# Feature gathers, slot additions, duplicate marks and the last layers of an eight-core evaluation kernel

## The chip, the cores and the metric

The kernel runs on the 8 cores of one Trainium2 chip. Each core has its own TensorE (matmuls), VectorE, ScalarE, GpSimd and a SyncE that issues transfers. Every core works on its own 256 rows of the batch and reads the same weights; the cores exchange nothing. The time is the device time of the slowest core in microseconds; the profile calls the engines PE, DVE, ACT, POOL and SP.

## The reference

```
def _one_hot_features(indices):
    feats = jnp.zeros((B, 4476), jnp.float32)
    return feats.at[batch_idx, indices].set(1.0)     # 30 indices a row; repeated ones count once
def transform(idx):
    return jnp.clip(_one_hot_features(idx) @ ft_w.T, -1.0, 1.0)      # ft_w: 512 x 4476
h = jnp.concatenate([transform(white_indices), transform(black_indices)], axis=1)
h = jax.nn.relu(h @ w1.T + b1)      # 512
h = jax.nn.relu(h @ w2.T + b2)      # 256
h = jax.nn.relu(h @ w3.T + b3)      # 128
out = (h @ wo.T + bo).squeeze(-1)   # 2048 rows
```

## The kernel before

A core's 256 rows on two sides make four blocks of 128 rows. **Three blocks are multiplied, one is gathered.** For the three, DVE makes one-hot codes (L350) of the indices in 24 groups, PE multiplies them into counts (`count`, L501, four matmuls a group, in a ring of three groups), and ACT turns each group's counts into a 0/1 matrix `multihot` (`place_multihot`, L448). PE then multiplies the multihot matrix with the 35 feature tiles of 128 features by 512 (L506). To keep float32 accuracy each weight tile is split: `make_high` on ACT (L458) rounds a pair of tiles to `high_part`, `make_low` on DVE (L243) subtracts it and leaves `low_part`, and PE multiplies with both. The weights come from HBM in 22 loads of a pair of tiles (SP, L260) into `stage`, a ring of eight pairs; load p+8 waits until low part p is made. The parts live in a ring of six pairs, whose highs wait for PE.

**The gathered block** needs no matmul: GpSimd fetches, for each of the 30 active indices, one feature row per batch row (`gather`, L281, 128 rows of 2 KB each) into a slot of `sums`. Slots 0 and 1 are kept; the slots 2 to 9 are filled several times. A gather with `again` true adds to what the slot holds as it lands; a plain one overwrites it, so it must wait until DVE has added the slot pair to slots 0 and 1 (`add_slots`, L377). `FILLS` lists these additions, and `ADDED_BEFORE` puts them ahead of numbered low parts on DVE, which runs its instructions in the order written. A repeated index must count once: DVE compares the list `listed` with itself (`mark`, L318 to L326) and points repeats to a row of zeros. `MARKED_COLUMNS` says in which pieces this is done and `MARKED_AFTER` after which groups of codes. The gathers 2 to 9 have a memset between them (`SPACED`).

The order of PE is written out too. `HIGH_BEFORE` puts the first high parts between ACT's copies, `TILES_BEFORE_COUNTS` puts matmuls with the tiles 0 to 5 between the counts, `WARMING` adds matmuls on zeros ahead of them, and `meet_blocks` takes the rest of the tiles 0 to 11 with their high parts. All low parts of these twelve follow, then the tiles 12 to 29, and the last five tiles block by block. As each block ends, DVE clips it (`clip`, L398) and PE turns it over (`turn`, L584); `turn(3)` is the gathered block, whose slots DVE merges and clips first (L414, L416). Then come the layers: layer 1 (L590) in high and low products, layer 2 (L655, L664), layer 3 (L674) and the output (L680), with ACT and DVE reading each result (L487, L438, L490). A "tile" below counts from 0; the low part p covers the tiles 2p and 2p+1.

## Time and profile before

| what | value |
|---|---|
| median of 3 runs | 93.96 us (93.62 to 94.04) |
| profiled execution, its own time | 93.77 us |
| its span, slowest core (6) | 92.0 us |
| spans of the eight cores | 90.9 to 92.0 us |
| PE, PE weight load busy | 94%, 75% |
| DVE, ACT, POOL busy | 73%, 47%, 57% |
| bytes moved, mean rate | 20.28 MB, 220 GB/s |

The span runs from a core's first to its last instruction; 1.77 us of the profiled execution lie around it. Times inside the span are counted from its start. A busy share near 1 says that an engine has something to do, not that this sets the end; the chain of work that ended last tells that. The views are of core 6, the slowest, unless another is named.

### The profile page before, as it was taken

The numbers are of one execution on the slowest core, as the hardware profiler recorded it, in microseconds if no ns is written. First come the engines' busy times: TensorE is split into PE (matmuls) and PEld (weight loads), VectorE is DVE, ScalarE is ACT, GpSimd is POOL, SyncE is SP. The second block draws the span as 40 slices with busy tenths as digits, with TensorE's granted clock in tenths as the row PEclk, the third lists the DMA queues.
The fourth block names the chain that finished last, engine by engine and source line by source line (L and its number), as shares of the span: only waits on it lengthen the run. The fifth ranks groups of instructions, "written<-read, shape, count | busy, mean of one in ns | idle before, by whom it ended". The sixth has DMA issues, their size and how long they took to land.

```text
span 92.0 us, 1314 instructions; the slowest of 8 cores (90.9 to 92.0 us)
## 1 busy us (share of the span) xinstructions
PE 86.5 (94%) x472; PEld 68.8 (75%) x472; DVE 67.1 (73%) x94; ACT 43.1 (47%) x62; POOL 52.8 (57%) x45
## 2 busy tenths in 40 slices
PE   3997969999999999999999999999999997999981
PEld 1354737767678888888888888888887996999960
DVE  0559999998999618967719381699189899999520
ACT  3223988998994058764323444400007820206252
POOL 7406999999998888888878828057808000000000
PEclk9999995799999999999999999999999999999999
DMA  1789999999977999999999999999972616000000
GB/s 14 153 187 274 312 303 290 315 313 330 328 193 189 322 299 259 297 292 302 295 305 297 304 298 332 284 326 331 304 235 43 192 30 255 0 0 0 0 7 0
DMA packets 7216, 20.28 MB, mean 220 GB/s; under 512 B 1336, under 2 KB 1833, under 8 KB 7209
## 3 DMA queue, kind: packets, MB, share of 16 engines
q1 hardware_dynamic: 4162, 12.18, 41.8%
q0 software_dynamic: 2912, 7.87, 32.5%
q10 hardware_dynamic: 135, 0.13, 0.4%
q8 instruction: 4, 0.07, 0.3%
q14 instruction: 3, 0.02, 0.1%
HBM read 20.18 MB, written 0.00 MB: 219 GB/s over the span
## 4 chain that ended last, share of the span: by engine, by line
PE 76%; DVE 13%; DMA 5%; issue 1%; SPq 1%; ACT 1%; ACTq 0%; DVEq 0%
PE banks L506 53%; PE banks L501 9%; PE banks L590 7%; DMA listed<-gather_indices_dram 5%; DVE sums L377 4%; DVE high_hot L350 3%; DVE low_hot L350 3%; PE banks L664 2%; PE banks L584 2%; PE banks L655 1%; PE banks L674 1%; DVE sums L414 1%; DVE repeated L324 1%; DVE marks L318 1%; DVE marks L322 0%
## 5 line engine op out<-in xcount | busy, mean ns | idle before, releaser
L281 POOL DMA_INDIRECT sums<-feature_rows_dram,rows_wanted x29 | 42.3, 1460 | 14.0 <-issue 9.5
L506 PE MATMUL banks<-high_part,multihot 128*128 128x512 f32 x105 | 33.7, 413 | 0.0
L458 ACT ACTIVATE high_part<-stage 128x1024 fp32r<-128x1024 f32 (+1 forms) x22 | 22.5, 1039 | 17.5 <-PE banks L506 17.5
L506 PE MATMUL banks<-low_part,multihot 128*128 128x512 f32 x105 | 29.3, 389 | 0.0
L243 DVE TENSOR_TENSOR low_part<-stage,high_part 128x1024 fp32r<-128x1024 f32 (+1 forms) x22 | 25.6, 1197 | 3.2 <-ACT high_part L458 2.6
L506 PEld LDWEIGHTS banks<-high_part,multihot 128*128 128x128 f32 x105 | 20.1, 193 | 4.1 <-ACT multihot L448 0.6
L506 PEld LDWEIGHTS banks<-low_part,multihot 128*128 128x128 f32 x105 | 19.7, 188 | 4.0
L377 DVE TENSOR_TENSOR sums<-sums 128x1024 f32<-128x1024 f32 x10 | 12.2, 1222 | 8.6 <-DMA sums<-feature_rows_dram,rows_wanted 8.6
L448 ACT ACTIVATE multihot<-banks 128x560 fp32r<-128x560 f32 x24 | 14.0, 644 | 6.3 <-PE banks L501 6.1
L501 PE MATMUL banks<-high_hot,low_hot 120*128 120x140 f16 x96 | 15.5, 306 | 1.4 <-DVE low_hot L350 1.0
L501 PEld LDWEIGHTS banks<-high_hot,low_hot 120*128 120x128 f16 x96 | 9.7, 123 | 6.8 <-issue 4.0
L350 DVE TENSOR_TENSOR high_hot<-codes,high 120x1120 f16<-120x1120 f16 (+1 forms) x13 | 9.0, 693 | 0.6 <-PE banks L501 0.4
L476 ACT ACTIVATE hidden_high<-banks 128x512 fp32r<-128x512 f32 x4 | 2.4, 598 | 14.2 <-PE banks L584 14.2
L524 PE MATMUL banks<-zeros 128*128 128x512 f16 x18 | 7.3, 536 | 1.4 <-POOL zeros L286 1.4
L350 DVE TENSOR_TENSOR low_hot<-codes,low 120x1024 f16<-120x1024 f16 (+1 forms) x13 | 8.3, 642 | 0.0
L487 ACT ACTIVATE stage<-banks,bias 128x256 f32<-128x256 f32 (+1 forms) x8 | 3.1, 419 | 7.6 <-PE banks L590 4.8
L300 POOL MEMSET spacer<- 128x800 f16 x8 | 6.3, 782 | 0.0
L590 PE MATMUL banks<-hidden_high,low_part 128*128 128x256 f32 x32 | 5.9, 286 | 0.0
L590 PE MATMUL banks<-hidden_high,high_part 128*128 128x256 f32 x32 | 5.6, 283 | 0.0
L590 PE MATMUL banks<-hidden_low,high_part 128*128 128x256 f32 x32 | 5.5, 279 | 0.0
L524 PEld LDWEIGHTS banks<-zeros 128*128 128x128 f16 x18 | 2.2, 129 | 3.9 <-issue 2.2
L590 PEld LDWEIGHTS banks<-hidden_high,low_part 128*128 128x128 f32 x32 | 4.6, 188 | 0.2 <-DVE low_part L243 0.2
(41 smaller groups left out, 47.1 us busy)
## 6 DMA issues: line engine op xcount, KB each, us to landing
stage<-weight_tiles_dram SPq DMA_DIRECT2D x21, 512.0 KB, 12.4
w_sb<-w_dram SPq DMA_DIRECT2D x1, 512.0 KB, 3.6
sums<-feature_rows_dram,rows_wanted POOLq DMA_INDIRECT x29, 9.7
stage<-weight_tiles_dram SPq DMA_DIRECT2D x1, 256.0 KB, 16.3
codes<-codes_dram ACTq DMA_DIRECT2D x1, 131.2 KB, 2.7
w_sb<-w_dram SPq DMA_DIRECT2D x1, 128.0 KB, 3.8
codes<-codes_dram SPq DMA_DIRECT2D x1, 120.0 KB, 2.6
identity<-identity_dram SPq DMA_DIRECT2D x1, 64.0 KB
```

Source lines behind the costliest of these rows:

```text
L243: return engine.tensor_tensor(low_part[:, in_ring(pair, RING), :], stage[:, in_ring(pair, STAGE_RING), :], high_part[:, in_ring(pair, RING ...
L281: nc.gpsimd.indirect_dma_start(out=sums[:, slot, :], out_offset=None, in_=feature_rows, in_offset=bass.IndirectOffsetOnAxis(ap=rows[:, num ...
L300: nc.gpsimd.memset(spacer[:, :], 0.0).then_inc(spacer_steps, 1)
L350: last = nc.vector.tensor_tensor(hot[:, slots, :, :], table.unsqueeze(1).to_broadcast(shape), wanted[:, quads].rearrange("p (g q) -> p g q ...
L377: nc.vector.tensor_tensor(sums[:, 0:KEPT, :], sums[:, 0:KEPT, :], sums[:, slot:slot + 2, :], ALU.add).then_inc(slots_added, 1)
L448: nc.scalar.activation(multihot[:, :, g * GROUP_COLUMNS:(g + 1) * GROUP_COLUMNS].rearrange("p h (q b) -> p h q b", b=QUAD), count_ring[:, ...
L458: nc.scalar.activation(high_part[:, in_ring(pair, RING), :], stage[:, in_ring(pair, STAGE_RING), :], ACT.Copy).then_inc(high_made, 1)
L487: nc.scalar.activation(to, source, ACT.Relu, bias=bias[:, column:column + 1]).then_inc(layer_read, 1)
L501: last = nc.tensor.matmul(count_ring[:, g % COUNT_RING, q, 0:COUNTS], low_hot[:, g % HOT_RING, :, q], high_hot[:, g % HOT_RING, :, q], sta ...
L506: return nc.tensor.matmul(transform[:, b, :], multihot[:, tile, b * TILE:(b + 1) * TILE], part[:, tile % RING, :], start=tile == FIRST_TIL ...
L524: nc.tensor.matmul(transform[:, 0, :], zeros[:, 0:TILE], zeros[:, :], start=True, stop=True)
L590: last = nc.tensor.matmul(layer1[:, t, 0:ROWS], part[:, tile % RING, t * TILE:(t + 1) * TILE], hidden[:, side, m, :], stop=final, start=si ...
```

## The change

It has seven parts. (1) The gathers 10 to 13, which added into the slots 2 to 5, are plain; 14 to 17 still add. (2) So there are 12 slot additions, not 10. Two stand ahead of the first low part, and the rest are spread over later places; none is left after the third clip. (3) The marks are made in two pieces, of 10 and 20 columns (before: 4, 12 and 14); the second follows the last codes. (4) Three high parts stand between ACT's copies (before: four), three matmuls with tiles 0 to 2 stand between the counts of the third block (before: six), and the tiles 6 and 7 follow the last copy in all blocks. (5) One more matmul on zeros. (6) `listed` is loaded from ACT's queue behind the codes, not from SP's. (7) The second half of layer 3's and the output's reading goes from ACT to DVE.

```diff
-GATHER_PLAN += [(KEPT + slot, True) for slot in range(SLOTS)]
+GATHER_PLAN += [(KEPT + slot, slot >= SLOTS // 2) for slot in range(SLOTS)]
...
-            found.append((slot, sum(GATHER_PLAN[n][0] == slot for n in range(end)), number))
-    return found
+            into = [n for n in range(end) if GATHER_PLAN[n][0] == slot]
+            found.append((into[-1], (slot, len(into), number)))
+    return [fill for _, fill in sorted(found)]
...
-HIGH_BEFORE = {4: 0, 9: 1, 12: 2, 18: 3}
+HIGH_BEFORE = {4: 0, 9: 1, 13: 2}
-ADDED_BEFORE = {11: 1, 13: 1, 15: 1, 16: 1}
+ADDED_BEFORE = {0: 2, 9: 1, 11: 1, 13: 1, 14: 1, 15: 1, 16: 1}
-TILES_BEFORE_COUNTS = [[1, 1, 0, 1, 1, 0, 1, 1], [1, 1, 1, 0, 1, 1, 1]]
+TILES_BEFORE_COUNTS = [[1, 1, 0, 1, 1, 0, 1, 1], [1, 0, 1, 0, 1, 0, 0]]
-WARMING = {0: 10, 1: 1, 2: 4, 4: 1, 6: 1, 8: 1}
+WARMING = {0: 10, 1: 1, 2: 5, 4: 1, 6: 1, 8: 1}
-MARKED_COLUMNS = [(0, 4), (4, 16), (16, 30)]
+MARKED_COLUMNS = [(0, 10), (10, 30)]
-MARKED_AFTER = {2: 0, 8: 1, 24: 2}
+MARKED_AFTER = {2: 0, 24: 1}
...
             sp.dma_start(low_codes, code_table[:, COUNTS:COUNTS + TILE, :]).then_inc(low_codes_loaded, 16)
-            sp.dma_start(listed[:, :], gather_indices).then_inc(listed_loaded, 16)
...
-            sp.wait_ge(layer_read, H1 // TILE + 3 * HALVES)
+            sp.wait_ge(layer_read, H1 // TILE + HALVES + 2)
+            sp.wait_ge(scores_made_dve, 1)
...
-            add_slots(4)
+            add_slots(8)
             make_low(EARLY_PAIRS - 1)
+            add_slots(9)
             clip(0)
-            add_slots(5)
+            add_slots(10)
             clip(1)
-            add_slots(6)
+            add_slots(11)
             make_hidden0_low(0)
             make_hidden0_low(1)
             clip(2)
-            for fill in range(7, len(FILLS)):
-                add_slots(fill)
...
+            dve.wait_ge(layer_done, (H1 + H2) // TILE + HALVES)
+            nc.vector.tensor_scalar(hidden3[:, halves[1]], layer3[1], bias[:, (H1 + H2) // TILE:(H1 + H2) // TILE + 1],
+                                    0.0, ALU.add, ALU.max).then_inc(hidden3_made_dve, 1)
+            dve.wait_ge(layer_done, (H1 + H2) // TILE + 2 * HALVES)
+            nc.vector.tensor_scalar(scores[:, halves[1]], last_sums[1], bias_out[:, :], None, ALU.add)\
+                .then_inc(scores_made_dve, 1)
...
             act.dma_start(high_codes, code_table[:, 0:COUNTS, :]).then_inc(high_codes_loaded, 16)
+            act.dma_start(listed[:, :], gather_indices).then_inc(listed_loaded, 16)
...
             meet_high(1, FIRST_TILES)
-            meet_blocks(SECOND_TILES, (0, 1))
             pe.wait_ge(multihot_ready, GROUPS)
             meet_blocks(FIRST_TILES, (2,))
-            meet_blocks(SECOND_TILES, (2,))
+            meet_blocks(SECOND_TILES, range(len(BLOCKS)))
```

On DVE, behind the last one-hot codes, stand the marks, the low parts (`low_part`) and the slot additions (`sums`), first before and then in the changed kernel:

```order
L318 TENSOR_TENSOR marks<-listed 128x420
L322 TENSOR_TENSOR marks<-marks,later 128x420
L324 TENSOR_REDUCE repeated<-marks 128x14
L326 TENSOR_TENSOR rows_wanted<-repeated,listed 128x14
L243 TENSOR_TENSOR low_part<-stage,high_part 128x1024 x11
L377 TENSOR_TENSOR sums<-sums 128x1024
L243 TENSOR_TENSOR low_part<-stage,high_part 128x1024 x2
```

```order
L321 TENSOR_TENSOR marks<-listed 128x600
L325 TENSOR_TENSOR marks<-marks,later 128x600
L327 TENSOR_REDUCE repeated<-marks 128x20
L329 TENSOR_TENSOR rows_wanted<-repeated,listed 128x20
L380 TENSOR_TENSOR sums<-sums 128x1024 x2
L246 TENSOR_TENSOR low_part<-stage,high_part 128x1024 x9
L380 TENSOR_TENSOR sums<-sums 128x1024
L246 TENSOR_TENSOR low_part<-stage,high_part 128x1024 x2
```

Two additions moved ahead of low part 0, and the third stands before low part 9, where the first stood before low part 11.

Also on DVE, from the low parts 15 to 17 to the merge of the gathered block (the two last `sums` rows, 128x512), before and then changed:

```order
L243 TENSOR_TENSOR low_part<-stage,high_part 128x1024 x2
L377 TENSOR_TENSOR sums<-sums 128x1024
L243 TENSOR_TENSOR low_part<-stage,high_part 128x1024
L398 TENSOR_SCALAR clipped<-banks 128x512
L377 TENSOR_TENSOR sums<-sums 128x1024
L398 TENSOR_SCALAR clipped<-banks 128x512
L377 TENSOR_TENSOR sums<-sums 128x1024
L391 TENSOR_TENSOR hidden_low<-banks,hidden_high 128x4x128 x2
L398 TENSOR_SCALAR clipped<-banks 128x512
L377 TENSOR_TENSOR sums<-sums 128x1024 x3
L414 TENSOR_TENSOR sums<-sums 128x512
L416 TENSOR_SCALAR sums<-sums 128x512
```

```order
L246 TENSOR_TENSOR low_part<-stage,high_part 128x1024 x2
L380 TENSOR_TENSOR sums<-sums 128x1024
L246 TENSOR_TENSOR low_part<-stage,high_part 128x1024
L380 TENSOR_TENSOR sums<-sums 128x1024
L401 TENSOR_SCALAR clipped<-banks 128x512
L380 TENSOR_TENSOR sums<-sums 128x1024
L401 TENSOR_SCALAR clipped<-banks 128x512
L380 TENSOR_TENSOR sums<-sums 128x1024
L394 TENSOR_TENSOR hidden_low<-banks,hidden_high 128x4x128 x2
L401 TENSOR_SCALAR clipped<-banks 128x512
L416 TENSOR_TENSOR sums<-sums 128x512
L418 TENSOR_SCALAR sums<-sums 128x512
```

The three additions behind the third clip are gone from there, and one new one stands ahead of the first clip.

On PE, the end of the counts (L501, L509 changed) and the matmuls with high parts (L506, L514 changed) that follow:

```order
L501 MATMUL banks<-high_hot,low_hot 128x140 x8
L506 MATMUL banks<-high_part,multihot 128x512
L501 MATMUL banks<-high_hot,low_hot 128x140 x4
L506 MATMUL banks<-high_part,multihot 128x512
L501 MATMUL banks<-high_hot,low_hot 128x140 x4
L506 MATMUL banks<-high_part,multihot 128x512
L501 MATMUL banks<-high_hot,low_hot 128x140 x4
L506 MATMUL banks<-high_part,multihot 128x512 x24
```

```order
L509 MATMUL banks<-high_hot,low_hot 128x140 x8
L514 MATMUL banks<-high_part,multihot 128x512
L509 MATMUL banks<-high_hot,low_hot 128x140 x8
L514 MATMUL banks<-high_part,multihot 128x512
L509 MATMUL banks<-high_hot,low_hot 128x140 x12
L514 MATMUL banks<-high_part,multihot 128x512 x27
```

Three of the matmuls with high parts moved from between the counts to behind them.

## Rows read from the trace of the kernel before

**Rows 1.** Spans and mean granted clock of two cores.

```profile
core 2: 90.9 us, clock 1.000
core 6: 92.0 us, clock 0.981
```

**Rows 2.** Chain that ended last: start us, us, what.

```profile
1.72 4.74 DMA listed<-gather_indices_dram
...
26.04 42.71 PE banks L506 x188
```

**Rows 3.** PE timeline, head: start us, us, engine line, operation, count, idle before.

```profile
13.49 0.68 PE L501 MATMUL banks<-high_hot,low_hot 120*128 120x140 f16 x4 [0.53 <-DVE low_hot L350]
...
20.54 0.50 PE L506 MATMUL banks<-high_part,multihot 128*128 128x512 f32 x1
...
31.41 8.32 PE L506 MATMUL banks<-low_part,multihot 128*128 128x512 f32 x36
```

**Rows 4.** ACT timeline, head.

```profile
14.20 0.64 ACT L448 ACTIVATE multihot<-banks 128x560 fp32r<-128x560 f32 x1 [0.70 <-PE banks L501]
...
22.14 1.05 ACT L458 ACTIVATE high_part<-stage 128x1024 fp32r<-128x1024 f32 x1
```

**Rows 5.** DVE timeline, head: marks of 4x4, 12x16 and 14x30, low parts.

```profile
10.94 0.35 DVE L318 TENSOR_TENSOR marks<-listed 128x192 f16<-128x192 int32 x1
...
12.10 0.73 DVE L350 TENSOR_TENSOR high_hot<-codes,high 120x1120 f16<-120x1120 f16 x1
...
22.86 0.59 DVE L318 TENSOR_TENSOR marks<-listed 128x420 f16<-128x420 int32 x1
...
24.61 6.90 DVE L243 TENSOR_TENSOR low_part<-stage,high_part 128x1024 fp32r<-128x1024 f32 x6
```

**Rows 6.** PE timeline, tail.

```profile
68.59 0.60 PE L584 MATMUL banks<-identity,clipped 128*128 128x128 f32 x4
...
69.53 0.66 PE L584 MATMUL banks<-identity,clipped 128*128 128x128 f32 x4
...
77.64 0.66 PE L584 MATMUL banks<-identity,sums 128*128 128x128 f32 x4 [0.51 <-DVE sums L416]
...
79.35 1.10 PE L590 MATMUL banks<-hidden_high,high_part 128*128 128x256 f32 x8
```

**Rows 7.** DVE timeline, tail.

```profile
66.52 0.69 DVE L398 TENSOR_SCALAR clipped<-banks 128x512 f32<-128x512 f32 x1 [1.94 <-PE banks L506]
...
72.66 3.73 DVE L377 TENSOR_TENSOR sums<-sums 128x1024 f32<-128x1024 f32 x3
```

**Rows 8.** `sums` on POOL: gathers 8, 10, 17 and 21, each with its landing.

```profile
L281 POOL DMA_INDIRECT sums<-feature_rows_dram,rows_wanted x1: 952/952/952, 24.1 to 24.1; - x1
...
DMA to landing us min/median/max: 5.4/5.4/5.4
...
L281 POOL DMA_INDIRECT sums<-feature_rows_dram,rows_wanted x1: 2597/2597/2597, 28.1 to 28.1; - x1
...
DMA to landing us min/median/max: 10.7/10.7/10.7
...
L281 POOL DMA_INDIRECT sums<-feature_rows_dram,rows_wanted x1: 1967/1967/1967, 44.9 to 44.9; - x1
...
DMA to landing us min/median/max: 13.4/13.4/13.4
...
L281 POOL DMA_INDIRECT sums<-feature_rows_dram,rows_wanted x1: 946/946/946, 52.6 to 52.6; - x1
...
DMA to landing us min/median/max: 12.8/12.8/12.8
```

**Rows 9.** Who waited for whom, core 2: total us, times, longest.

```profile
DVE sums L377 <- DMA sums<-feature_rows_dram,rows_wanted: 1.1, 1, 1.1
```

**Rows 10.** ACT timeline, end.

```profile
89.05 0.62 ACT L487 ACTIVATE stage<-banks,bias 128x128 f32<-128x128 f32 x2 [0.83 <-PE banks L674]
89.89 0.61 ACT L490 ACTIVATE scores<-banks,bias_out 1x128 f32<-1x128 f32 x2 [0.21 <-PE banks L680]
```

More of the change, by code:

```diff
@@ L218, in nnue_kernel @@
         hidden2_made_dve = sem("hidden2_made_dve")
+        hidden3_made_dve = sem("hidden3_made_dve")
+        scores_made_dve = sem("scores_made_dve")
         stored = sem("stored")
@@ L385, in _ @@
                 make_low(pair)
-            assert fill == 4
+            assert fill == 8
             def make_hidden0_low(i):
@@ L482, in _ @@
             outputs += [(H1 // TILE, H1 // TILE + 1, layer2[0][:, half], hidden2[:, 0, half]) for half in halves]
-            outputs += [((H1 + H2) // TILE, (H1 + H2) // TILE + h + 1, layer3[h], hidden3[:, half])
-                        for h, half in enumerate(halves)]
+            outputs += [((H1 + H2) // TILE, (H1 + H2) // TILE + 1, layer3[0], hidden3[:, halves[0]])]
             for column, done, source, to in outputs:
@@ L487, in _ @@
                 nc.scalar.activation(to, source, ACT.Relu, bias=bias[:, column:column + 1]).then_inc(layer_read, 1)
-            for h, half in enumerate(halves):
-                act.wait_ge(layer_done, (H1 + H2) // TILE + HALVES + h + 1)
-                nc.scalar.activation(scores[:, half], last_sums[h], ACT.Identity, bias=bias_out[:, :])\
-                    .then_inc(layer_read, 1)
+            act.wait_ge(layer_done, (H1 + H2) // TILE + HALVES + 1)
+            nc.scalar.activation(scores[:, halves[0]], last_sums[0], ACT.Identity, bias=bias_out[:, :])\
+                .then_inc(layer_read, 1)
         @block.tensor
@@ L678, in _ @@
             for h, half in enumerate(halves):
-                pe.wait_ge(layer_read, inputs + HALVES + h + 1)
+                if h == 0:
+                    pe.wait_ge(layer_read, inputs + HALVES + 1)
+                else:
+                    pe.wait_ge(hidden3_made_dve, 1)
                 nc.tensor.matmul(last_sums[h], bias[:, 7:8], hidden3[:, half], start=True, stop=True)\
```

## The prediction

> **What bounds the kernel now.** I read the cores first [rows 1]: core 6 is the slowest at 92.0 us, core 2 ends at 90.9 us. Both run the same program, so something early differs between them. The chain that ended last shows it: on core 6 it begins with the load of `listed`, which lands at 6.46 us [rows 2], while DVE was free for its marks at about 5.5. Then the chain lies on PE: from 26.04 us one unbroken run of 188 matmuls of 0.227 us each [rows 2]. The timelines of the head say what sets the start of that run. PE waited 0.53 us for codes at 13.49 [rows 3], ACT was 0.70 us idle at 14.20 [rows 4], and then ACT alone paces everything up to PE's first matmul of the second block at 20.54: eight copies of 0.53 us and two high parts of 0.95 us, 6.15 us, from 14.20 to 20.35. In the tail PE has one stall: `turn(3)` at 77.64 waits for DVE [rows 6], which runs three additions from 72.66 [rows 7], a merge and a clip. Two places can thus shorten the kernel, the head up to 20.5 and the stall at 77; between them only a new stall can change anything.
>
> **The head.** DVE loses the marks of 12 columns, which took from 10.94 to 12.10 us: 1.16 us less [rows 5]. The first piece grows from 16 to 100 elements; between the operations of 16 and of 192 elements each of three operations grows by 0.09 to 0.18 us, half of which is 0.21 us in all. So the codes of the groups 8 and on are ready 0.95 us earlier. PE cannot follow so far: count 7 waits for ACT's ring as before, and count 8 stands right behind it and one matmul on zeros, at about 12.8 to 13.0 instead of 13.49 [rows 3]. ACT's 6.15 us chain starts 0.5 to 0.7 us earlier, with the 0.21 us of the longer first piece against it. I take **-0.5 us** (bounds -0.3 and -0.7). The fourth high part goes from between the copies at 22.14 us [rows 4] to behind them, which frees ACT by 0.95 us there, while PE now must wait for the last copy with 24 matmuls still to do, where 20 were left before. The last count ends at PE's time 20.54 + 7 counts of 0.52 us + 3 matmuls = 24.9, three matmuls (0.68 us) cover ACT's last copy (0.64 us), so the wait is about zero, and PE's work between 20.54 and 31.41 [rows 3] is the same. The matmul on zeros, 0.2 us, stands where PE waits for codes. Both are nothing; if the cover fails, a few tenths.
>
> `listed` is issued from ACT's queue at about 1.5 us, 0.2 earlier than on SP's, and the weights behind it start 0.4 us earlier too. Bounds: if it lands before 5.5, core 6 gains 0.95 us; if the weights now hold it up, it can lose as much. I take **-0.2 us**, the shift of the issue, since nothing else is certain.
>
> A rule bears on this. The Trainium skill, page "DMA: Bandwidth & Descriptors", section "Queues, rings and completion order", says that each DMA engine takes turns between the queue rows that have work. By that, a list in ACT's own row need not stand in a row with SP's weights, and would land early on each core; the sum would be lower by 0.75 us. The row of 4.74 us for 15 KB [rows 2] shows only that the present place is slow.
>
> **The first low part.** Before, DVE began it at 24.61 [rows 5]. Now the marks have 600 elements, not 420: by the slope from 192 elements (1.16 us) to 420 (22.86 to 24.61, 1.75 us) 0.47 us more. Two additions of 1.14 us follow. The second needs gather 5, which was issued at 17.7 and landed at 26.4 by the same view as [rows 8]. So low part 0 is made at about 28.8 instead of 25.8. PE wants it at 31.41 - 0.7 = 30.7 and then a pair each 1.36 us, where DVE makes one each 1.14 us (6.90 us for six) [rows 5]. Cover 1.9 us; nothing is lost. Weight load 8 is issued 3 us later for the same reason; PE wants its tile 16 only at about 44, so this costs nothing either, but it leaves the transfer engines to the gathers for a while.
>
> **The tail.** The three additions after `clip(2)` go. Merge and clip then end at 72.66 + 0.73 + 0.44 = 73.8 instead of 77.6. PE was free at 76.98 (the eight matmuls before it take 0.117 us each), so 77.64 - 76.98 = 0.66 us go. Behind the turn, PE took from 77.64 to 79.35, 1.71 us [rows 6], for work of 0.36 + 0.93 = 1.29 us, because low part 19 came only after the merge; it moves up with it, 0.42 us. Together **-1.08 us**, with no end that gives less unless DVE is late for another reason. What is late next: nothing on DVE; `turn(3)` is then followed by ACT's reading within 0.7 us, covered by eight matmuls. Bounds -0.66 and -1.08.
>
> **The end.** Two readings of 128 columns of layer 3 take ACT 0.62 us, two of the output 0.61 us [rows 10]. The second of each starts 0.27 us behind the first, but its matmul ends 0.24 us behind the first one's too. On DVE it begins about 0.05 us earlier in each stage and takes about as long: **-0.1 us** (bounds 0 and -0.3).
>
> **The gathers and DVE's order.** This is where a gain can be given back. Before, the addition of the gathers 18 and 19 was the last before `clip(0)` with low part 18. Now four pairs of gathers must land before `clip(0)`. On core 6 gather 21 landed at 52.6 + 12.8 = 65.4 us, gather 17 at 44.9 + 13.4 = 58.3, gather 10 at 28.1 + 10.7 = 38.8, gather 8 at 24.1 + 5.4 = 29.5 [rows 8]. The adding ones came 19.5/7 = 2.79 us apart, the plain ones 7.1/4 = 1.78 us. Four made plain save 4 x 1.0 = **4.0 us** of landing time. Gathers 9 and 10 took 9.3 us together, 3.7 us more than two at 2.79, while six weight loads stood in the other queue; those come 3 us later now, and I take a third of the excess, 1.3 us. Gather 21 lands at 65.4 - 5.3 = 60.1 us (bounds: 62.9 if only the engines' time saved counts, 58.4).
> Behind it DVE has the addition, low parts 16 and 17, an addition, low part 18, an addition (6 x 1.14) and `clip(0)` (0.60): it ends at 60.1 + 7.4 = 67.5. PE wants the second clip at 69.53 - 0.7 = 68.8 [rows 6], and between the two clips lie an addition and a clip, 1.75 us, so the first must end at 67.1. The stall is **+0.4 us** on core 6 (0 to 2.8). On core 2 the additions waited only 1.1 us in all for gathers [rows 9], since its gathers are issued some 4.5 us earlier; there it is nothing.
> The Trainium skill, page "Collectives: The Full Stack", section "The bandwidth ceiling: the fold count and why AG ≠ RS ≠ AR", says that an add in a transfer costs by its second source read. By that a plain gather takes half an adding one's time, 4 x 1.4 = 5.6 us saved, and the stall is gone; here [rows 8] it is nearer two thirds.
>
> **The sum.** On core 6: 93.77 - 0.5 - 0.2 - 1.08 - 0.1 + 0.4 = 92.29 us for an execution like the profiled one; the median of the runs is 0.19 us above it, so 93.96 - 1.48 = **92.5 us**. Core 2 would end at 90.9 - 0.5 - 1.08 - 0.1 = 89.2, so it doesn't decide.
>
> **The rivals.** (a) `listed` lands before 5.5 us on every core. Then core 6 is like core 2 and its gathers too: 92.5 - 0.75 - 0.4 = 91.3 us. For it: four of the eight cores show it already without the change. Against: nothing proves that ACT's queue is served better. (b) DVE's order takes back the gain, the rival on the other side. If gather 21 lands only 2.5 us earlier, at 62.9, low parts 16 and 17 are late too, PE stalls 1.0 us there, then 1.5 us at `turn(0)` and 0.9 us at `turn(1)`: 3.4 us instead of 0.4, which gives 95.5 us; a landing at 61.4 gives 94.1, the point from which it is slower than now. For it: each of the six additions after low part 8 waits in order with low parts behind it. Against: the later weight loads. (c) The head gives nothing, because ACT's chain or the wait for the last copy takes the 0.5 us: 93.0 us. (d) The stall on `turn(3)` was covered by nothing else, but a late gather 29 takes its place: before, it was issued at 70.36 behind an addition that stood after `clip(0)`; now that addition stands before low part 16, so this is as good as excluded.
>
> **How the numbers follow.** The forecast and its neighbours without a stall or with up to 1 us: 0.50. (a) 0.27. (c) 0.08. (b) 0.15, of which 0.05 end between 93.5 and 94.4. The range reaches from (a), 91.2, to the start of (b), 94.1; beyond lie under 0.2. A measurement of this kernel can tell about 0.5% (0.47 us) from no change: below 93.49 is faster, 0.82; within 0.5% 0.08; slower 0.10.
>
> **What would show it.** In the changed profile: PE's first matmul of the second block at about 20.0 on core 6; low part 0 begun at about 27.6; no PE wait at `turn(3)`, 1.3 us from there to the next high products; DVE's waits for gathers before the low parts 14 to 16 and a PE wait at `turn(0)` and `turn(1)` only where a core's `listed` landed late. The prediction is wrong if PE waits for a low part between 31 and 64 us, if `listed` lands after 7 us, or if gather 21 lands after 61.4.

## The result, and the profile after

The changed kernel takes **99.29 us** (median of 4 runs, 98.52 to 99.69) against 93.79 us (93.46 to 94.04) on the same chip: a ratio of 1.058, with a 95% interval of 1.050 to 1.066. I had forecast 92.5 us and a range up to 94.1. Medians below are over all executions of a kernel and ratios over those outside the chip's slower state, so that differences between kernels are taken from the ratios. The profiled execution took 99.12 us. Its cores:

```profile
core 0: 94.7 us, clock 1.000
...
core 3: 97.4 us, clock 0.965
core 4: 94.3 us, clock 1.000
...
core 6: 95.9 us, clock 0.964
```

Every core is slower than the slowest before, so this is no matter of one late list: core 2, for which the prediction had reckoned with 89.2 us, takes 95.6. Three readings of the changed kernel's core 6 follow, the core that the prediction was worked out on; its list came as late as before (first marks at 6.43 us, 6.48 before). The first is PE's timeline (start us, us, engine line, operation, count, idle before), in the place of [rows 3, 6]:

```profile
31.43 1.75 PE L514 MATMUL banks<-low_part,multihot 128*128 128x512 f32 x7
...
71.46 0.66 PE L591 MATMUL banks<-identity,clipped 128*128 128x128 f32 x4 [2.69 <-DVE clipped L401]
...
73.27 1.12 PE L591 MATMUL banks<-identity,clipped 128*128 128x128 f32 x4 [0.60 <-DVE clipped L401]
...
75.04 0.63 PE L514 MATMUL banks<-high_part,multihot 128*128 128x512 f32 x1
75.47 0.54 PE L514 MATMUL banks<-low_part,multihot 128*128 128x512 f32 x1
75.84 0.39 PE L514 MATMUL banks<-high_part,multihot 128*128 128x512 f32 x1
...
79.58 0.60 PE L591 MATMUL banks<-identity,clipped 128*128 128x128 f32 x4
...
81.89 0.60 PE L591 MATMUL banks<-identity,sums 128*128 128x128 f32 x4
```

PE begins the low parts where it did (31.41 in [rows 3]), so the head gave nothing. Then it waits 2.69 us at `turn(0)` and 0.60 us at `turn(1)`, for DVE's clips, where it waited for neither before. `turn(3)` waits no more, as forecast. And there is a second loss that I had not priced: behind `turn(1)` matmuls begin each 0.43 us (75.04 to 75.47), where 0.23 us is the rule; from 75.84 on they have their pace again. Set against the times of before, with core 3, the slowest, beside it:

| stretch, us | core 6 before | after | core 3 before | after |
|---|---|---|---|---|
| first low part starts | 31.41 | 31.43 | 31.21 | 30.65 |
| from there to `turn(0)` | 37.18 | 40.03 | 37.17 | 40.29 |
| `turn(0)` to `turn(1)` | 0.94 | 1.81 | 0.95 | 2.23 |
| `turn(1)` to `turn(2)` | 5.13 | 6.31 | 5.16 | 7.81 |
| `turn(2)` to `turn(3)` | 2.98 | 2.31 | 2.98 | 2.31 |
| `turn(3)` to the output's store | 12.89 | 12.53 | 12.89 | 12.54 |
| the output's store is issued | 90.53 | 94.42 | 90.36 | 95.83 |

Core 3 loses 3.12 us up to `turn(0)`, of which 2.28 are the wait there and the rest lies behind low parts that came late, 1.28 us up to `turn(1)` (1.10 of wait), and 2.65 us by slow matmuls behind it, and gets back 0.56 + 0.67 + 0.35 us: +5.47. The second reading is DVE's timeline of the tail, in the place of [rows 7]:

```profile
65.84 1.23 DVE L380 TENSOR_TENSOR sums<-sums 128x1024 f32<-128x1024 f32 x1
66.98 1.22 DVE L246 TENSOR_TENSOR low_part<-stage,high_part 128x1024 fp32r<-128x1024 f32 x1
69.58 1.23 DVE L380 TENSOR_TENSOR sums<-sums 128x1024 f32<-128x1024 f32 x1 [1.37 <-DMA sums<-feature_rows_dram,rows_wanted]
70.72 0.68 DVE L401 TENSOR_SCALAR clipped<-banks 128x512 f32<-128x512 f32 x1
71.39 1.23 DVE L380 TENSOR_TENSOR sums<-sums 128x1024 f32<-128x1024 f32 x1
72.53 0.68 DVE L401 TENSOR_SCALAR clipped<-banks 128x512 f32<-128x512 f32 x1
```

Both clips stand behind an addition. The one at 69.58 is addition 9, of the gathers 24 and 25, and it waits 1.37 us for the transfer; `clip(0)` stands right behind it and cannot be done before 71.3. Without that wait PE would still have waited 1.3 us of its 2.69, since low parts, additions and clip stand in a row behind addition 7 (62.30 us), which waited for gather 21. On the other seven cores addition 7 itself waits 0.86 to 2.29 us for its transfer, addition 9 at most 0.97. On core 0 no addition behind addition 7 waits for a transfer, and PE still loses 4.25 us up to `turn(0)`, first at a low part. DVE, then PE there:

```profile
63.94 1.23 DVE L380 TENSOR_TENSOR sums<-sums 128x1024 f32<-128x1024 f32 x1 [2.01 <-DMA sums<-feature_rows_dram,rows_wanted]
...
69.62 1.22 DVE L380 TENSOR_TENSOR sums<-sums 128x1024 f32<-128x1024 f32 x1
...
66.35 0.50 PE L514 MATMUL banks<-low_part,multihot 128*128 128x512 f32 x1 [2.35 <-DVE low_part L246]
```

The third reading gives, on core 6 again, the gathers 21 and 25 and their landings, to be held against gather 21 in [rows 8]:

```profile
L284 POOL DMA_INDIRECT sums<-feature_rows_dram,rows_wanted x1: 946/946/946, 48.9 to 48.9; - x1
...
DMA to landing us min/median/max: 13.2/13.2/13.2
...
L284 POOL DMA_INDIRECT sums<-feature_rows_dram,rows_wanted x1: 948/948/948, 58.7 to 58.7; - x1
...
DMA to landing us min/median/max: 10.7/10.7/10.7
```

Gather 21 landed at 62.1 us (65.4 before), gather 25 at 69.4. Before, gather 25 was issued at 63.0 and landed 5.2 us later:

```profile
L281 POOL DMA_INDIRECT sums<-feature_rows_dram,rows_wanted x1: 1221/1221/1221, 63.0 to 63.0; - x1
...
DMA to landing us min/median/max: 5.2/5.2/5.2
```

That is 68.2 us: the gather on which `clip(0)` now hangs came **1.2 us later** than before, although four of the gathers ahead of it do less work. The landings in a row, core 6: gather 10 at 32.5 (38.8), 17 at 55.2 (58.3), 21 at 62.1 (65.4), 23 at 65.7 (66.9), 25 at 69.4 (68.2). The gain is made early and eaten up late.

That is the core whose list came late. Where the list is early (first marks at 5.37 us), there is no gain at gather 21 at all: core 7 before, then core 5 of the changed kernel.

```profile
L281 POOL DMA_INDIRECT sums<-feature_rows_dram,rows_wanted x1: 942/942/942, 48.5 to 48.5; - x1
...
DMA to landing us min/median/max: 12.3/12.3/12.3
...
L284 POOL DMA_INDIRECT sums<-feature_rows_dram,rows_wanted x1: 1069/1069/1069, 46.5 to 46.5; - x1
...
DMA to landing us min/median/max: 14.5/14.5/14.5
```

Gather 21 landed at 60.8 and at 61.0 us, gather 25 at 66.4 and at 68.5. And on these cores PE is ready for `turn(0)` a microsecond earlier than on core 6.

### The profile page after: what moved, and what is told of

It reads as the page before. It is cut to its first block, busy times and chain, and to the rows that moved or that the text cites. A ratio compares the mean times of both kernels' runs of the same rounds, so it can differ in the third digit from the quotient of the medians.

```text
span 97.4 us, 1316 instructions; the slowest of 8 cores (94.3 to 97.4 us)
## 1 busy us (share of the span) xinstructions
PE 89.2 (92%) x473; PEld 71.0 (73%) x473; DVE 70.1 (72%) x94; ACT 42.8 (44%) x60; POOL 47.8 (49%) x45
## 3 DMA queue, kind: packets, MB, share of 16 engines
q0 software_dynamic: 2656, 7.87, 28.6%
## 4 chain that ended last, share of the span: by engine, by line
PE 31%; DMA 24%; POOL 13%; issue 10%; DVE 10%; ACT 10%; POOLq 0%; DVEq 0%
DMA sums<-feature_rows_dram,rows_wanted 24%; PE banks L597 12%; POOL sums L284 12%; ACT multihot L458 6%; PE banks L532 6%; PE banks L514 4%; DVE sums L380 4%; ACT high_part L468 3%; PE banks L509 2%; PE banks L591 2%; PE banks L671 2%; DVE high_hot L353 2%; DVE low_hot L353 1%; PE banks L662 1%; PE banks L681 1%
## 5 line engine op out<-in xcount | busy, mean ns | idle before, releaser
L284 POOL DMA_INDIRECT sums<-feature_rows_dram,rows_wanted x29 | 37.6, 1297 | 16.5 <-DVE sums L380 10.4
L514 PE MATMUL banks<-high_part,multihot 128*128 128x512 f32 x105 | 33.4, 412 | 0.6 <-ACT high_part L468 0.4
L514 PE MATMUL banks<-low_part,multihot 128*128 128x512 f32 x105 | 30.5, 400 | 0.2 <-DVE low_part L246 0.2
L514 PEld LDWEIGHTS banks<-high_part,multihot 128*128 128x128 f32 x105 | 20.3, 195 | 5.6 <-ACT high_part L468 0.7
L514 PEld LDWEIGHTS banks<-low_part,multihot 128*128 128x128 f32 x105 | 20.3, 193 | 5.1 <-DVE low_part L246 1.0
L380 DVE TENSOR_TENSOR sums<-sums 128x1024 f32<-128x1024 f32 x12 | 14.7, 1224 | 11.6 <-DMA sums<-feature_rows_dram,rows_wanted 11.5
L509 PE MATMUL banks<-high_hot,low_hot 120*128 120x140 f16 x96 | 15.0, 306 | 0.3 <-ACT multihot L458 0.3
L509 PEld LDWEIGHTS banks<-high_hot,low_hot 120*128 120x128 f16 x96 | 10.2, 120 | 4.1 <-issue 2.1
L597 PE MATMUL banks<-hidden_high,high_part 128*128 128x256 f32 x32 | 6.3, 311 | 0.0
L597 PEld LDWEIGHTS banks<-hidden_high,high_part 128*128 128x128 f32 x32 | 5.4, 222 | 0.2
L591 PE MATMUL banks<-identity,clipped 128*128 128x128 f32 x12 | 2.4, 331 | 3.4 <-DVE clipped L401 3.4
```

The source lines that it names most:

```text
L284: nc.gpsimd.indirect_dma_start(out=sums[:, slot, :], out_offset=None, in_=feature_rows, in_offset=bass.IndirectOffsetOnAxis(ap=rows[:, num ...
L380: nc.vector.tensor_tensor(sums[:, 0:KEPT, :], sums[:, 0:KEPT, :], sums[:, slot:slot + 2, :], ALU.add).then_inc(slots_added, 1)
L509: last = nc.tensor.matmul(count_ring[:, g % COUNT_RING, q, 0:COUNTS], low_hot[:, g % HOT_RING, :, q], high_hot[:, g % HOT_RING, :, q], sta ...
L514: return nc.tensor.matmul(transform[:, b, :], multihot[:, tile, b * TILE:(b + 1) * TILE], part[:, tile % RING, :], start=tile == FIRST_TIL ...
L591: last = nc.tensor.transpose(turned[i % 2][:, m * TILE:(m + 1) * TILE], source[:, m * TILE:(m + 1) * TILE], identity[:, :])
L597: last = nc.tensor.matmul(layer1[:, t, 0:ROWS], part[:, tile % RING, t * TILE:(t + 1) * TILE], hidden[:, side, m, :], stop=final, start=si ...
```

## Why the gathers came no earlier

The transfer engines are shared with the weight loads. This section reads how their time was spent, and what delays the last gathers is argued from it, not shown. Stretches of core 6, first before, then after (busy time of each engine, granted clock, DMA share, GB/s):

```profile
26.00:28.00 2.00, 2.00 (x10) 1.50 (x9) 2.00 (x2) 1.92 (x3) 1.79 (x1) 1.00 0.68 175
...
30.00:66.00 36.00, 36.00 (x160) 29.83 (x160) 22.85 (x20) 13.81 (x13) 26.57 (x18) 1.00 1.04 303
66.00:72.00 6.00, 6.00 (x33) 4.85 (x32) 4.84 (x6) 2.37 (x4) 2.78 (x3) 1.00 0.54 169
```

```profile
26.00:28.00 2.00, 2.00 (x9) 1.66 (x10) 1.97 (x3) 2.00 (x3) 1.70 (x2) 1.00 0.26 80
...
30.00:66.00 36.00, 36.00 (x161) 29.80 (x160) 26.10 (x23) 13.80 (x13) 24.96 (x18) 1.00 1.01 296
66.00:72.00 6.00, 3.31 (x18) 2.50 (x17) 4.63 (x5) 0.00 (x0) 1.58 (x2) 1.00 0.75 266
```

Two things are to be seen. From 26 to 28 us the engines have half as much to do as before: weight load 8 waits for low part 0, which stands behind the two added additions, and is issued at 28.8 us, not 25.9. From 30 to 66 us they are full in both kernels and move no more per microsecond, 296 GB/s against 303. Behind 66 us the rate is 266 against 169. By these rows, with 178 GB/s against 215 from 28 to 30 us, 0.26 MB are put off before 30 us and 0.25 MB more up to 66, and 0.58 MB more are moved behind it. The last weight load is late with them, first before, then after:

```profile
L260 SPq DMA_DIRECT2D stage<-weight_tiles_dram x1: 328/328/328, 50.3 to 50.3; - x1
...
DMA to landing us min/median/max: 16.3/16.3/16.3
```

```profile
L262 SPq DMA_DIRECT2D stage<-weight_tiles_dram x1: 327/327/327, 52.3 to 52.3; - x1
...
DMA to landing us min/median/max: 19.3/19.3/19.3
```

It landed at 71.6 us, not 66.6, right among the gathers 22 to 29. ACT now waits for weights too (core 6, who waited for whom: total us, times, longest), which core 6 did not before:

```profile
ACT high_part L468 <- DMA stage<-weight_tiles_dram: 18.0, 9, 2.7
...
DVE sums L380 <- DMA sums<-feature_rows_dram,rows_wanted: 9.0, 7, 2.9
POOL sums L284 <- DVE sums L380: 6.8, 3, 2.9
```

The last two rows are a loop: a gather is issued when DVE has added its slot's pair, and DVE's next addition waits for a landing.

The first hole is not enough to explain the late end, though. In the kernel before with nothing but a delay ahead of low part 0 (tried below; core 6, marks at 5.37 us) load 8 goes out at 27.7 us, yet the last load lands at 66.1 and gather 25 at 66.8, as before on core 7. So it takes something more of the change to make the last gathers late, and which part that is stays open.

How much a plain gather saves can be read directly from the queue of the gathers (packets, MB, share of 16 engines over the span), core 6 before and after:

```profile
q0 software_dynamic: 2912, 7.87, 32.5%
```

```profile
q0 software_dynamic: 2656, 7.87, 28.6%
```

32.5% of 92.0 us are 29.9 us, 28.6% of 95.9 us are 27.4: four gathers made plain save **2.5 us** of the engines' time, 0.6 us each. I had taken 1.0 each from the spacing of landings, which holds the weight loads' time as well. This share fell on all eight cores, by 3.1 to 4.7 points. The bytes are the same, the packets 64 fewer for each gather made plain. By these sums a plain gather takes 0.83 us and an adding one 1.45, 1.7 times as much. The Trainium skill, page "Collectives: The Full Stack", section "The bandwidth ceiling: the fold count and why AG ≠ RS ≠ AR", puts an add's cost down to its second source read; this case agrees in kind and comes out a little below two times.

## The experiments

**Which part of the change is it?** The first kernel is the one before with the gathers and the additions of the change, and nothing else.

```diff
-GATHER_PLAN += [(KEPT + slot, True) for slot in range(SLOTS)]
+GATHER_PLAN += [(KEPT + slot, slot >= SLOTS // 2) for slot in range(SLOTS)]
...
-ADDED_BEFORE = {11: 1, 13: 1, 15: 1, 16: 1}
+ADDED_BEFORE = {0: 2, 9: 1, 11: 1, 13: 1, 14: 1, 15: 1, 16: 1}
...
+            add_slots(8)
             make_low(EARLY_PAIRS - 1)
+            add_slots(9)
             clip(0)
...
```

> The kernel before with the four plain gathers and the 12 additions in their new places, nothing else. Theory: nearly the whole loss is here, 98 to 100 us. Rival: the head or its sum with the gathers costs, and this ends below 95 us.

Measured: 98.65 us, ratio 1.038 (1.029 to 1.046), with waits at `turn(0)` of 0.35 to 2.83 us and the lower clock on five of eight cores. By the ratios that is 3.8 of the change's 5.8%.

The second is the changed kernel with the gathers, the additions and the tail's order of before.

```diff
-GATHER_PLAN += [(KEPT + slot, slot >= SLOTS // 2) for slot in range(SLOTS)]
+GATHER_PLAN += [(KEPT + slot, True) for slot in range(SLOTS)]
...
-ADDED_BEFORE = {0: 2, 9: 1, 11: 1, 13: 1, 14: 1, 15: 1, 16: 1}
+ADDED_BEFORE = {11: 1, 13: 1, 15: 1, 16: 1}
...
```

> The changed kernel with the gathers and the additions of before: only the marks, the high parts, the matmul on zeros, the list's queue and the split of the last readings are changed. Theory: this part gives the head's 0.5 us and the end's 0.1 us, about 93.2 us against 93.8. Rival (the new head or the list's queue is what costs): above 95 us.

Measured: 94.02 us, ratio 1.000 (0.995 to 1.004). So there is no loss without the gathers and additions, and the marks, highs, list and end by themselves are worth nothing. The profile says why the head is; PE's timeline on core 6:

```profile
17.79 0.50 PE L515 MATMUL banks<-high_part,multihot 128*128 128x512 f32 x1 [0.41 <-ACT high_part L469]
...
30.46 1.75 PE L515 MATMUL banks<-low_part,multihot 128*128 128x512 f32 x7
```

The first matmul that uses high part 2 waits 0.41 us: the change moved this high part from ahead of copy 12 to ahead of copy 13, while PE's order wants its tile as early as before. The same wait stands in the changed kernel (core 5: 0.41 us, core 3: 0.40 us).

**Is it the place of the clips?** Two kernels are the changed one, with additions moved behind the clips.

```diff
             add_slots(8)
             make_low(EARLY_PAIRS - 1)
-            add_slots(9)
             clip(0)
-            add_slots(10)
+            add_slots(9)
             clip(1)
-            add_slots(11)
             make_hidden0_low(0)
             make_hidden0_low(1)
             clip(2)
+            add_slots(10)
+            add_slots(11)
```

> The changed kernel with one thing moved: additions 8 to 11 stand as before the change, 8 before low part 18, 9 behind the first clip, 10 and 11 behind the third. Theory (the additions of late gathers hold the clips, PE stalls at the turns, then its clock falls): the stalls at turn(0) and turn(1) and the low clock behind them go, some 6 us of span; about 93 us in all, with a stall at turn(3) back. Rival (the idle stretch of the transfer engines at 26 to 30 us sets the end whatever the order on DVE): stays above 97 us, with the wait at turn(3).

Measured: 95.55 us, ratio 1.008 (1.003 to 1.013). With one addition fewer ahead of `clip(0)` it takes, by the ratios, some 4.7 us less than the changed kernel. PE still waits at `turn(1)` on all eight cores, on seven of them 0.60 to 0.72 us, on core 6 for 1.67 us, where the clip stands behind gather 25:

```profile
71.54 0.66 PE L591 MATMUL banks<-identity,clipped 128*128 128x128 f32 x4 [1.67 <-DVE clipped L401]
```

The other goes one addition further.

```diff
-            add_slots(8)
             make_low(EARLY_PAIRS - 1)
-            add_slots(9)
             clip(0)
-            add_slots(10)
+            add_slots(8)
             clip(1)
-            add_slots(11)
+            add_slots(9)
             make_hidden0_low(0)
             make_hidden0_low(1)
             clip(2)
+            add_slots(10)
+            add_slots(11)
```

> The changed kernel with its twelve additions, but in the tail the order of before: low part 18, first clip, addition 8, second clip, addition 9, the two hidden low parts, third clip, additions 10 and 11. Theory (an addition of late gathers ahead of a clip is the loss): no wait at turn(0) and at most a few tenths at turn(1) and none at turn(3), where the run with additions 8 and 9 ahead of the clips still lost 1 to 3 us; about 93.3 us, level with before. Rival (low parts 16 and 17 behind addition 7, or the transfers): still above 94.5 us.

Measured: 93.59 us, ratio 0.996 (0.993 to 1.000): all of the loss is gone, with the four plain gathers and the early additions still there. PE waits at no turn on any core. Its gathers are no earlier: gather 25 lands at 69.9 us on core 6, later than in the changed kernel, and costs 0.3 us there (`turn(1)` to `turn(2)` takes 5.47 us, not 5.13) and on core 2, and nothing elsewhere, since the first clip behind it is the third one. Core 7, the slowest, has the one wait for DVE that is left, for a low part behind the gathers:

```profile
65.26 0.50 PE L514 MATMUL banks<-low_part,multihot 128*128 128x512 f32 x1 [0.71 <-DVE low_part L246]
```

**What is the slow pace behind the turns?** PE is kept busy while it waits.

```diff
             def turn(i):
+                for _ in range((10, 5, 0, 0)[i]):
+                    nc.tensor.matmul(banks[:, BANKS - 1, :], zeros[:, 0:TILE], zeros[:, :], start=True, stop=True)
```

> The changed kernel with ten matmuls on zeros ahead of turn(0) and five ahead of turn(1), into a bank that nothing uses then, so that PE has work while it waits for DVE's clips (2.3 and 1.1 us of wait on core 3). Theory (the stalls themselves lower the clock, and the clock's price comes on top of them): every core shows a granted clock of 1.0 behind turn(1), the time from turn(1) to turn(2) is 5.13 us on all cores as on core 4, and the kernel takes about 2 us less than the changed one, 97 us. Rival (the clock falls for another reason, as it did on three cores in the head before the change): the clock and the time stay.

Measured: 97.46 us, ratio to before 1.037 (1.030 to 1.044), which is about 2 us less than the changed kernel. In the profiled execution no core falls below a mean clock of 0.998, and `turn(1)` to `turn(2)` takes 5.11 to 5.16 us on all eight. In the changed kernel the stretch from 74 to 80 us reads thus on core 4 and on core 6 (PE busy first, PEclk is the third number from the end):

```profile
74.00:80.00 6.00, 6.00 (x48) 5.79 (x47) 4.59 (x7) 3.08 (x5) 0.00 (x0) 1.00 0.27 101
```

```profile
74.00:80.00 6.00, 6.00 (x39) 5.50 (x37) 4.50 (x7) 3.01 (x4) 0.00 (x0) 0.85 0.36 112
```

So the granted clock was at its lower level, 1.2 GHz, for a part of that stretch on core 6, and on four more cores (1, 3, 5, 7); PE had idled at both turns before. On core 2 it fell earlier, behind the wait of 1.83 us for a low part: matmuls begin each 0.43 us from 66.4 to 69.4 us. On cores 0 and 4 PE idled at both turns too and kept its clock. With matmuls in place of the idle time the clock stays at 2.4 GHz. The waits themselves are still there, filled with zeros (core 1):

```profile
68.94 2.33 PE L582 MATMUL banks<-zeros 128*128 128x512 f16 x10
71.11 0.60 PE L593 MATMUL banks<-identity,clipped 128*128 128x128 f32 x4
...
72.02 1.25 PE L582 MATMUL banks<-zeros 128*128 128x512 f16 x5
73.11 0.60 PE L593 MATMUL banks<-identity,clipped 128*128 128x128 f32 x4
```

**What do the early additions do?** First the changed kernel with its two early additions three low parts later, so that loads 8 to 10 go out sooner.

```diff
-ADDED_BEFORE = {0: 2, 9: 1, 11: 1, 13: 1, 14: 1, 15: 1, 16: 1}
+ADDED_BEFORE = {3: 2, 9: 1, 11: 1, 13: 1, 14: 1, 15: 1, 16: 1}
```

> The changed kernel with its first two additions behind low part 2, not ahead of low part 0, so that the weight loads 8 to 10 are issued some 2.4 us earlier and the gathers 10 and on about 3 us later. Theory (the order before the clips costs): no better than the changed kernel by more than 1 us, maybe worse, since gathers 20 to 25 land later; 98.5 to 101 us. Rival (the delay of the weight loads costs): the loss goes, below 96 us.

Measured: 97.9 us, ratio 1.041 (1.032 to 1.049), some 1.6 us less than the changed kernel. The waits did not shrink: PE waits 0.87 to 2.13 us for a low part on all eight cores, 1.2 to 1.4 us at `turn(0)` on six, and up to `turn(1)` it has lost 4.5 us against the kernel before (mean of the cores; 4.2 in the changed kernel). What came back lies behind: `turn(1)` to `turn(2)` takes 5.12 to 5.16 us on seven cores, where the changed kernel took 6.3 to 7.8 on five. So moving the two additions gives nothing at the turns, and the gain is the clock's. Then the kernel before with such a delay alone: four additions on DVE, whose result nobody reads, ahead of low part 0, so that load 8 goes out late.

```diff
+            wait_loaded(dve, 0)
+            for number in range(4):
+                if number: dve.wait_ge(delayed, number)
+                nc.vector.tensor_tensor(clipped[0][:, :], stage[:, 0, :], stage[:, 1, :], ALU.add).then_inc(delayed, 1)
+            dve.wait_ge(delayed, 4)
```

> The kernel before with four additions of 128x512 on DVE ahead of low part 0, which nobody needs: they hold low part 0, and with it the weight loads 8 to 13, back by some 2.6 us, as the two moved additions do. Theory (cover in front of the low parts and of the loads): the time stays within 0.3 us of before, though the transfer engines idle more at 26 to 30 us and the gathers 20 to 25 land later. Rival (this delay is a large part of the loss): over 1.5 us slower than before.

Measured: 95.24 us, ratio 1.014 (1.010 to 1.019). The first low part starts where it did (30.26 us on core 4), but `turn(3)` waits up to 1.38 us, on core 5:

```profile
79.05 0.66 PE L590 MATMUL banks<-identity,sums 128*128 128x128 f32 x4 [1.38 <-DVE sums L422]
```

So a delay like this is not free, which the prediction had taken. But it brings no wait at `turn(0)` or `turn(1)` on any core, and where the list was early (cores 4 and 6) the span is 90.9 us as before. How much of the 1.3 us is the loads' stays open: in this execution the list was also later than usual on cores 1 and 5 (marks at 6.72 and 7.05 us), which makes every gather late.

**Does the order need plain gathers?** The kernel before, its eight adding gathers kept, with additions moved ahead of the clips: two of them, then one.

```diff
             make_low(EARLY_PAIRS - 1)
+            add_slots(5)
+            add_slots(6)
             clip(0)
-            add_slots(5)
+            add_slots(7)
             clip(1)
-            add_slots(6)
+            add_slots(8)
             make_hidden0_low(0)
             make_hidden0_low(1)
             clip(2)
-            for fill in range(7, len(FILLS)):
-                add_slots(fill)
+            add_slots(9)
```

> The kernel before, all eight adding gathers kept, with additions 5 and 6 ahead of the first clip, 7 and 8 ahead of the next two steps and one behind the third clip. Gathers 22 and 23 land at 66.9 us there, so addition 6 ends at 68.1 and the first clip at 68.7, where PE wants it at 67.1. Theory (the order on DVE holds the clips, whatever the kind of gather): waits of 1 to 2 us at turn(0) and turn(1), about 95.5 us. Rival (it takes the plain gathers and the late loads): level with the run that moved one addition, 93.6.

Measured: 94.27 us, ratio 1.003 (1.000 to 1.006). The wait at `turn(3)` is gone and 1.0 us with it; waits at `turn(0)` or `turn(1)` on five cores take it back, though not the 95.5 us expected; here core 4:

```profile
69.30 0.66 PE L585 MATMUL banks<-identity,clipped 128*128 128x128 f32 x4 [0.54 <-DVE clipped L398]
...
71.03 0.66 PE L585 MATMUL banks<-identity,clipped 128*128 128x128 f32 x4 [0.61 <-DVE clipped L398]
```

```diff
             make_low(EARLY_PAIRS - 1)
+            add_slots(5)
             clip(0)
-            add_slots(5)
+            add_slots(6)
             clip(1)
-            add_slots(6)
+            add_slots(7)
             make_hidden0_low(0)
             make_hidden0_low(1)
             clip(2)
-            for fill in range(7, len(FILLS)):
-                add_slots(fill)
+            add_slots(8)
+            add_slots(9)
```

> The kernel before with only the tail's additions moved up: addition 5 (gathers 20 and 21, landed at 65.3 us) ahead of the first clip, 6 and 7 behind the first and the second, so that two stand behind the third clip, not three. All eight adding gathers stay. Theory: the wait at turn(3) goes with 1.0 us, a wait of up to 0.4 us at turn(0) comes on cores with late gathers; about 93.0 us against 93.9. Rival: the clips are held as in the changed kernel and nothing is gained, 93.9 or more.

Measured: 93.59 us, ratio 0.995 (0.992 to 0.998). With one addition moved PE waits for no clip at the first two turns; two behind `clip(2)` do little harm (0.22 us at `turn(3)` on core 1, whose marks began at 6.64 us). That is the tail's gain of the change, without a plain gather. In a row, by the last gather that must have landed before each clip:

| kernel | plain 10 to 13 | ahead of `clip(0)` | ahead of `clip(1)` | ratio |
|---|---|---|---|---|
| before | no | 19 | 21 | 1 |
| one addition moved | no | 21 | 23 | 0.995 |
| changed, two fewer ahead of `clip(0)` | yes | 21 | 23 | 0.996 |
| two additions moved | no | 23 | 25 | 1.003 |
| changed, one fewer | yes | 23 | 25 | 1.008 |
| changed | yes | 25 | 27 | 1.058 |

The time follows the two columns in the middle, and up to 23 and 25 there it makes no difference that shows whether the gathers add or overwrite. Two things are left untested: the changed kernel's own order (25 and 27) with adding gathers, and why the last step costs 5% where the one before cost 1.

**What is left for the head?** The changed kernel with the tail mended as above, high part 2 back ahead of copy 12, and one matmul on zeros fewer; then the same head and end with the adding gathers and the one moved addition.

```diff
-HIGH_BEFORE = {4: 0, 9: 1, 13: 2}
+HIGH_BEFORE = {4: 0, 9: 1, 12: 2}
-WARMING = {0: 10, 1: 1, 2: 5, 4: 1, 6: 1, 8: 1}
+WARMING = {0: 10, 1: 1, 2: 4, 4: 1, 6: 1, 8: 1}
```

> The changed kernel, its four plain gathers included, with the tail's additions in the order of before, high part 2 ahead of copy 12 and four matmuls on zeros. Theory: the head's 0.4 us comes on top of what the tail's order alone gave; about 93.2 us, below the kernel before by 0.8%. Rival (plain gathers cost by themselves): no better than 93.6 and clearly behind the run that keeps the eight adding gathers with the same head.

Measured: 93.36 us, ratio 0.993 (0.990 to 0.995). PE on core 0, its marks at 5.37 us:

```profile
29.78 8.32 PE L514 MATMUL banks<-low_part,multihot 128*128 128x512 f32 x36
```

On the cores whose marks began at 5.37 us this stood at 30.25 and 30.29 us before, and at 30.06, 30.07 and 30.65 in the changed kernel (cores 5, 0 and 3). The head so mended is worth 0.5 us at this point, as the change itself was not. In the kernel's time only 0.3% of it shows (0.993 against 0.996 with the change's head, two intervals that overlap): PE waits 0.20 to 0.69 us for a low part on four cores.

The other kernel is this one, with the gathers of before and the tail's order of the one moved addition.

```diff
-GATHER_PLAN += [(KEPT + slot, slot >= SLOTS // 2) for slot in range(SLOTS)]
+GATHER_PLAN += [(KEPT + slot, True) for slot in range(SLOTS)]
...
-ADDED_BEFORE = {0: 2, 9: 1, 11: 1, 13: 1, 14: 1, 15: 1, 16: 1}
+ADDED_BEFORE = {11: 1, 13: 1, 15: 1, 16: 1}
...
```

> The same tail, with the change's head (two pieces of marks, three high parts between the copies, list on ACT's queue, last readings split), but high part 2 ahead of copy 12 as before and four matmuls on zeros, not five. Theory: tile 4's matmul no longer waits 0.4 us for high part 2, and the head gives up to 0.4 us; about 92.7 us. Rival: the head gives nothing, level with the run that has the tail's order alone.

Measured: 93.37 us against 93.95 of the kernel before on that chip, 0.6% less by the medians. The ratio given for it, 0.977 (0.971 to 0.983), compares only three of its twelve executions, those near its fastest one of 91.62 us, so I don't take it for the gain; the rest lie between 93.09 and 94.76 us. By the medians this and the kernel above are the fastest here, 0.6 to 0.7% below the kernel before; the interval of the one above (0.990 to 0.995) lies below 1. No run tells them apart.

## Why the prediction was wrong, step by step

- **The gathers and DVE's order: the step that failed.** It said +0.4 us on core 6; the waits at the turns came to 3.3 us there, and core 3 lost 4.4 us up to `turn(1)`. It had four faults. The saving was mis-sized: 5.3 us on gather 21, of which 3.3 came on core 6, since the engines' time saved is 2.5 us, not 4.0. It called the other cores free (core 2: "nothing"): on core 5, with the list as early as on core 7 before, gather 21 landed at 61.0 us against 60.8, no saving at all, and core 2 lost 5.7 us up to `turn(1)`. It looked at gather 21 alone, and took the gathers 22 to 25 for present, though the change puts their additions ahead of `clip(0)` too. PE is ready for `turn(0)` at 68.59 us [rows 6], so gather 25 had to land by 68.59 - 0.60 - 1.14 = 66.8 us; on core 6 it landed at 68.2 even before, and this is 1.37 us of the wait. And it counted on the late weight loads for a lasting help: gather 10 came 6.3 us earlier, gather 21 3.3, and the gathers 25 to 27 landed 1.2 to 1.7 us later than before.
- **The clock: a term left out.** Stalls of this length were priced as waits alone. On six of eight cores they were followed by matmuls at the lower clock, 2.65 us on core 3. Keeping PE busy gave about 2 us of the kernel's time back.
- **The rival that came true** was (b), DVE's order taking back the gain, by its place and its sign. It gave 95.5 us at its worst and had a chance of 0.15, since the later weight loads were held against it. Its saving of 2.5 us was the engines' time that came out, and it had the low parts late, as they were on cores 0, 2 and 3. Even its worst end lacked the clock's part and gather 25.
- **The head: wrong in size.** -0.5 us forecast. On the three cores with equally early marks 0.2 us came twice and 0.4 were lost once, on those with late ones nothing (31.05 and 31.41 before, 31.48 and 31.43 after). I had followed ACT's chain only as a sum; the high part that the change put one copy later was the one that PE needed first. With it back in place the 0.5 us are there.
- **`listed`: nothing.** The marks began between 5.37 and 6.71 us on the eight cores, 5.37 to 6.48 before, and still late on core 6. Rival (a), that ACT's queue makes the list early everywhere, did not come; for it the prediction counted four cores with an early list before, while three began their marks below 5.5 us (5.37, 5.37 and 5.41). The Trainium skill, page "DMA: Bandwidth & Descriptors", section "Queues, rings and completion order", lets each engine take turns between queue rows; here a row of its own did not make 15 KB land sooner. What makes it late on some cores stays open.
- **The tail: right.** `turn(2)` to `turn(3)` took 2.31 us in place of 2.98, and 0.36 us more went behind it: 1.03 us, against 1.08.
- **The end: nothing.** From layer 3's first matmul to the store 2.44 us on core 3, 2.43 before; -0.1 had been taken.
- **The first low part** was begun at 27.5 us on core 6, as said, and PE waited for none before 64 us. That it costs nothing held for PE and not for the transfers.

Open: the gathers alone give +3.8% and the rest alone nothing, yet both together +5.8%. With the gathers alone PE has lost 3.0 us up to `turn(1)` (mean of the cores), in the changed kernel 4.2; why the rest of the change adds to it no run shows. What makes the last gathers late is open too.

## What to carry to other kernels

Before moving work ahead of something that is waited for, look up the landing of the last transfer on which that work hangs, in the trace at hand, and hold it against the moment the waiter is ready; a hoped-for saving upstream comes second. Do so on every core and not only on the slowest: the one with the least slack may be another. Where two queues keep the transfer engines full, a gain for the first transfers need not last to the one that is waited for; and a saving is to be read from a queue's share of the engines' time, not from the spacing of landings. A stall of PE is to be priced with the slow matmuls that may follow it.

## What the runs showed of the hardware

- A gather of 128 rows that adds cost the transfer engines about 1.7 times a plain one (1.45 and 0.83 us), with 64 packets more and the same bytes.
- Idle stretches of 2.7 and 0.6 us around 1.2 us of work on PE were followed by the lower clock, on core 6 from about 73.3 to 75.8 us; on cores 0 (1.21 and 0.60 us) and 4 (1.75 and 1.09 us) none followed. On core 2 a wait of 1.83 us for a low part was followed by it too, on core 0 one of 2.35 us was not.
- Load and gather together moved about 300 GB/s per core from 30 to 66 us in each kernel, whichever gathers added.
